# Audio tower with a router and eight experts on one Trainium2 core: w2 split chunk by chunk ahead of use, x2 turned by DVE and a trip through memory

**Profiler page.** How to read it: one execution, slowest core, us unless ns; L and a number is a source line. 1 busy time by engine, 2 the same in 40 slices (tenths; PEclk the granted TensorE clock), 3 DMA queues, 4 the chain that set the end, 5 groups by cost and what they waited for, 6 DMA issues and landing times. The chain is left out here.

```text
span 3180.9 us, 49412 instructions
## 1 busy us (share of the span) xinstructions
PE 3037.1 (95%) x16147; PEld 2548.9 (80%) x16147; DVE 2056.1 (65%) x4401; ACT 1046.8 (33%) x1932; POOL 1211.9 (38%) x1042
## 2 busy tenths in 40 slices
PE   7887599999999999999999999999889999999998
PEld 6876488888888888888888888888668888888887
DVE  6878555655655655655655655655487788778875
ACT  3564333233233233233233333233233332233232
POOL 3931122222222222222222222222257667756755
PEclk8898799999999999999999999999889999999999
DMA  4567511121121121121111111111213432333232
GB/s 126 142 177 224 183 29 29 28 57 28 28 56 29 28 51 34 28 48 37 28 43 42 28 40 45 28 38 34 72 40 86 87 72 33 86 87 69 35 59 32
DMA packets 234208, 194.77 MB, mean 61 GB/s; under 512 B 84376, under 2 KB 226162, under 8 KB 230050
## 3 DMA queue, kind: packets, MB, share of 16 engines
q1 hardware_dynamic: 208012, 158.71, 18.5%
q0 software_dynamic: 24336, 34.68, 6.8%
q10 hardware_dynamic: 1766, 0.20, 0.0%
HBM read 101.41 MB, written 92.14 MB: 61 GB/s over the span
## 5 line engine op out<-in xcount | busy, mean ns | idle before, releaser
L90 PE MATMUL ps_m<-a_hi,w_hi 128*128 128x504 f32 x2048 | 807.3, 394 | 15.0 <-DVE w_lo L881 15.0
L92 PE MATMUL ps_m<-a_hi,w_lo 128*128 128x504 f32 x2048 | 795.8, 389 | 0.0
L91 PE MATMUL ps_m<-a_lo,w_hi 128*128 128x504 f32 x2048 | 795.6, 388 | 0.0
L1027 ACT ACTIVATE relu<-ps_m,rb 128x504 f32<-128x504 f32 x512 | 349.1, 683 | 1224.2 <-PE ps_m L92 1213.9
L996 POOL CAST a_part<-a_rest 128x504 bf16<-128x504 f32 x256 | 182.5, 713 | 1401.4 <-DVE a_rest L1156 1401.4
L90 PEld LDWEIGHTS ps_m<-a_hi,w_hi 128*128 128x128 f32 x2048 | 385.3, 188 | 93.1 <-DVE w_lo L881 15.4
L1153 DVE CAST a_part<-relu 128x504 bf16<-128x504 f32 x256 | 108.3, 423 | 532.7 <-ACT relu L1027 531.1
L92 PEld LDWEIGHTS ps_m<-a_hi,w_lo 128*128 128x128 f32 x2048 | 384.9, 188 | 80.1
L91 PEld LDWEIGHTS ps_m<-a_lo,w_hi 128*128 128x128 f32 x2048 | 385.5, 188 | 75.1
L1761 PE MATMUL ps_o<-d_w,d_a_hi 128*128 128x512 f32 x1216 | 429.8, 397 | 0.0
L1658 ACT ACTIVATE d_relu<-ps_d,d_b 128x512 f32<-128x512 f32 (+1 forms) x320 | 208.8, 665 | 559.5 <-PE ps_d L92 535.3
(11 more groups left out here) (268 smaller groups left out, 4597.3 us busy)
## 6 DMA issues: line engine op xcount, KB each, us to landing
rows_scratch<-rows SPq DMA_DIRECT2D x32, 608.0 KB, 6.9
d_rows<-rows_scratch SPq DMA_DIRECT2D x7, 2432.0 KB, 8.7
w_raw<-in_L_ffn_eW SPq DMA_DIRECT2D x16, 1024.0 KB, 11.2
h_scratch<-xn SPq DMA_DIRECT2D x64, 252.0 KB
result<-c_h SPq DMA_DIRECT2D x32, 504.0 KB
c_h<-h_scratch SPq DMA_DIRECT2D x31, 504.0 KB
c_y<-y_scratch SPq DMA_DIRECT2D x31, 504.0 KB
x_in<-in_x SPq DMA_DIRECT2D x64, 224.0 KB
```

What stands on the lines that cost most here:

```text
L90: pe.matmul(out, w_hi, x_hi, start=start, stop=False)
L91: pe.matmul(out, w_hi, x_lo, start=False, stop=False)
L92: return pe.matmul(out, w_lo, x_hi, start=False, stop=stop)
L1027: act.activation(relu[:, t % RELU], ps_m[t % MM][:, 0:GT], ACT.Relu, bias=bias[:, t:t + 1]).then_inc(relu_done, 1)
```

**Timings so far.**

| what | value |
|---|---|
| median of three runs | 3174.49 us |
| profiled execution: its own time, its span | 3182.66 us, 3180.9 us |
| TensorE matmul busy, DVE, ACT, POOL | 3037.1, 2056.1, 1046.8, 1211.9 us |
| router on TensorE, first transpose to last gather | 345.6 to about 2301 us |
| TensorE from 432 to 493 us | busy 61.00 of 61.00 us, granted clock 1.00 |
| granted clock 350 to 356, 379 to 383.2 us | 0.52, 0.51 |
| last act of states on ACT; first act of router on ACT | 333.45 us; 333.73 us |
| issue of the two bias loads on SyncE's queue | 18.76 us together, from 335.87 us |
| landing of single transfers: 76 KB, 128 KB, 254 KB | 2.4, 3.2, 3.9 us |
| landing of the store of the routed rows, 608 KB | 6.3 us from 1063.75 us |

**Task.**

```python
# x: (128, 125, 256); tok convolves over time with 32 taps and applies two
# 256x256 products; attn is a long convolution per channel (a state space model)
h = tok(x, ...)
h = h + attn(layernorm(h), ...)
h = h + ffn(layernorm(h), ...)

def ffn(x, rW1, rb1, rW2, rb2, rW3, rb3, eW1, eb1, eW2, eb2):   # T = 126, C = 256, H = 1024, E = 8
    h = relu(x @ rW1 + rb1)
    h = relu(h @ rW2 + rb2)
    scales = softmax(h @ rW3 + rb3)
    topk_scales, topk_experts = top_k(scales, 2)
    # each sequence sends a token to its two experts, 19 places for each expert;
    # expert: relu(x @ eW1 + eb1) @ eW2 + eb2; the outputs are summed by scale
```

**Change tried.** Five things change together. The biases, w3 and the identity are brought or made in the states phase. In the first group, w2 is rounded by ACT and subtracted by DVE before and around the first transposes, POOL no longer takes part, and layer two waits chunk by chunk. For all groups but the first, x2 is transposed in 32x32 blocks by DVE, stored to memory, and read back by four loads in the transposed order. Groups are 512 columns wide (128 a sequence, the last two of each are padding) in place of 504. SyncE's queue stores h2 and loads the next inputs before it stores the routed rows.

```diff
+SQ = 32
+FILLED = 6
+GW = GB * P
...
 def phase_states(...)
             sp.dma_start(raw["w1"][:], A["L0_ffn_rW1"].rearrange("(k p) n -> p k n", p=P)).then_inc(raw_in, 16)
+            sp.dma_start(small["raw3"][:], A["L0_ffn_rW3"].rearrange("(k p) n -> p k n", p=P)).then_inc(small_in, 16)
+            for name, dst in (("L0_ffn_rb1", small["rb1"]), ("L0_ffn_rb2", small["rb2"])):
+                sp.dma_start(dst[:], A[name].rearrange("(k p) -> p k", p=P),
+                             allow_slow_non_contiguous=True).then_inc(small_in, 16)
+            sp.dma_start(small["rb3"][:], bass.AP(A["L0_ffn_rb3"].tensor, 0, [[0, P], [1, E]])).then_inc(small_in, 16)
             for k in range(HC):
...
+            pool.memset(small["ident"][:], 0.0).then_inc(filled, 1)
+            pool.wait_ge(filled, RING // LD + 1)
+            pool.affine_select(out=small["ident"][:], in_=small["ident"][:], compare_op=ALU.not_equal, fill=1.0, base=0,
+                               pattern=[[-1, P]], channel_multiplier=1).then_inc(filled, 1)
...
 def phase_router(...)
         def moving(name, chunks, dt=F32R, side="left"):
-            return sb(name, [P, chunks, GS], dt, side)[:, :, 0:GT]
+            return sb(name, [P, chunks, GS], dt, side)[:, :, 0:GW]
...
+        x2_blocks = x2_all[:].rearrange("p b (j s) -> p j b s", s=SQ)
+        turned = h2_all[:].rearrange("p b c -> p (b c)").rearrange("p (j b s) -> p j b s", b=GB, s=SQ)
...
+        def xT_from(g, c):
+            return ps_x[c][:, 0:GW] if isinstance(g, int) and g == 0 else xT_raw[:, c]
...
+            def move_turned(g):
+                wait(sp, turned_ready, g)
+                sp.dma_start(turned_dram.rearrange("p j n -> p (j n)"), h2_all[:].rearrange("p b c -> p (b c)"))\
+                  .then_inc(turned_moved, 16)
+                wait(sp, turned_moved, MOVED * (g - 1) + 16)
+                for j in range(P // SQ):
+                    at = slice(j * SQ, (j + 1) * SQ)
+                    src = bass.AP(turned_dram.tensor, j * GB * SQ, [[C * GB, SQ], [P * GB, CC], [C * GB * SQ, P // SQ], [1, GB * SQ]])
+                    sp.dma_start(xT_raw[at].rearrange("p c (i n) -> p c i n", i=P // SQ), src).then_inc(turned_moved, 16)
...
-            def turn(g):
+            def turn(g, more=True):
+                store_h2(g + 1)
+                if more:
+                    load(g + 2)
                 store_rows(g - 1)
-                store_h2(g + 1)
-                load(g + 2)
+                move_turned(g + 1)
...
-            for k in range(0, 6, 2):
-                w2_low(pool, k)
...
             def copy_xT(g):
-                wait(act, xT_done, g + 1)
+                if isinstance(g, int) and g == 0:
+                    act.wait_ge(xT_done, 1)
+                else:
+                    wait(act, turned_moved, MOVED * g)
                 for c in range(CC):
-                    act.copy(xT_hi[:, c], ps_x[c][:, 0:GT]).then_inc(xT_hi_ready, 1)
+                    act.copy(xT_hi[:, c], xT_from(g, c)).then_inc(xT_hi_ready, 1)
...
-                    relus(g, 0, range(4))
-                    w2_high(range(2))
-                    relus(g, 0, [4, 5])
-                    w2_high([2, 3])
-                    relus(g, 0, [6, 7])
-                    w2_high(range(4, HC))
+                    relus(g, 0, range(NT))
                     left_gone(act)
...
                 part1(g)
-                relus(g, 1, [5])
+                relus(g, 1, [5, 6])
                 if prep:
                     copy_xT(g + 1)
-                relus(g, 1, [6, 7])
+                relus(g, 1, [7])
...
                 act.copy(w["w1_hi"][:], raw["w1"][:]).then_inc(hi_done, 1)
+                w2_high([0, 1])
                 norm(0)
+                w2_high([2])
                 copy_xT(0)
+                w2_high(range(3, HC))
                 act.wait_ge(small_in, 64)
...
+            def turn_x2(g):
+                wait(dve, norm_done, GB * (g + 1))
+                wait(dve, h2_stored, 16 * (g + 1))
+                dve.transpose(turned, x2_blocks).then_inc(turned_ready, 1)
...
                 if not route:
-                    for k in (1, 3, 5, 6, 7):
+                    for k in range(6, HC):
                         w2_low(dve, k)
...
                 splits(g, 1, [4])
+                if prep:
+                    turn_x2(g + 1)
                 part2(g)
-                splits(g, 1, [5])
+                splits(g, 1, [5, 6])
                 if prep:
                     split_xT(g + 1)
-                splits(g, 1, [6, 7])
+                splits(g, 1, [7])
...
             def before():
+                dve.memset(x2_all[P - SQ:P], 0.0)
                 stats_of(0)
...
+                for k in range(2):
+                    w2_low(dve, k)
                 split_xT(0)
+                for k in range(2, 6):
+                    w2_low(dve, k)
...
                         if n_layer == 1 and t == 0:
+                            if isinstance(g, int) and g == 0:
+                                pe.wait_ge(w2_ready, k + 1)
                             wait(pe, lo_ready, g * TILES + k + 1)
...
-                    pe.wait_ge(w2_ready, HC)
-                    pe.wait_ge(consts_ready, 7)
+                    pe.wait_ge(consts_ready, 6)
...
-                layer(g, 1, [4, 5])
-                if prep:
-                    transpose_x2(g + 1)
-                layer(g, 1, [6, 7])
+                layer(g, 1, range(4, NT))
...
             def before():
-                pe.wait_ge(consts_ready, 1)
-                transpose_x2(0)
+                pe.wait_ge(filled, FILLED)
+                transpose_first()
                 pe.wait_ge(w1_ready, 1)
```

More of the change, by code:

```diff
@@ L617, in _, with phase_states @@
             turn(TURNS, conv_=False)
-def phase_states(nc, A, scratch, xn, hankel, raw, raw2_in, y_stored, h1_first, h1_first_in):
+def phase_states(nc, A, scratch, xn, hankel, raw, raw2_in, y_stored, h1_first, h1_first_in, small, small_in, filled):
     CH = 4
@@ L629, in phase_states @@
     RING = UNITS // 2
+    assert FILLED == RING // LD + 2
     assert UNITS * CH == HANKEL == CQ and SLOTS == HANKEL_SLOTS and TURNS_B == NQ
@@ L637, in phase_states @@
         slot_ready = ctx.enter_context(nc.semaphore("slot_ready"))
-        zeroed = ctx.enter_context(nc.semaphore("zeroed"))
         y_done = ctx.enter_context(nc.semaphore("y_done"))
@@ L662, in _ @@
             for n in range(0, RING, LD):
-                pool.memset(toep[TOP:T, n * CH:(n + LD) * CH, 0:TOP], 0.0).then_inc(zeroed, 1)
+                pool.memset(toep[TOP:T, n * CH:(n + LD) * CH, 0:TOP], 0.0).then_inc(filled, 1)
+            pool.wait_ge(filled, RING // LD)
+            pool.memset(small["ident"][:], 0.0).then_inc(filled, 1)
+            pool.wait_ge(filled, RING // LD + 1)
+            pool.affine_select(out=small["ident"][:], in_=small["ident"][:], compare_op=ALU.not_equal, fill=1.0, base=0,
+                               pattern=[[-1, P]], channel_multiplier=1).then_inc(filled, 1)
             for i in range(TURNS_B - 1):
@@ L698, in turn @@
                         if isinstance(i, int) and i == 0 and n < RING:
-                            pe.wait_ge(zeroed, n // LD + 1)
+                            pe.wait_ge(filled, n // LD + 1)
                         pe.wait_ge(slot_ready, i * SLOTS + n // LD + 1)
@@ L723, in _, with phase_router @@
             turn(TURNS_B - 1, quarter(TURNS_B - 1))
-def phase_router(nc, A, scratch, w, raw, raw2_in, xn, y_stored, h1_first, h1_first_in, result, d):
+def phase_router(nc, A, scratch, w, raw, raw2_in, xn, y_stored, h1_first, h1_first_in, raw3, small_in, filled, result, d):
     h1_dram, y_dram, rows_dram, meta_dram = scratch["h1"], scratch["y"], scratch["rows"], scratch["meta"]
@@ L759, in phase_router @@
         onehot = sb("onehot", [T, GB * E, CAP], BF16)
-        logT = sb("logT", [P, GT])
+        logT = sb("logT", [P, GW])
         logit = sb("logit", [T, GB, E])
@@ L771, in phase_router @@
         w["w1_lo"] = sb("w1_lo", [P, CC, HID], F32R)
-        raw3 = sb("raw3", [P, HC, E])
         h1 = sb("c_h1", [T, NQ, GB, CQ])
         y = sb("c_y", [T, NQ, GB, CQ])
-        h2 = sb("c_h2", [T, GB, C])
-        x2 = sb("c_x2", [T, GB, C])
+        h2_all = sb("c_h2", [P, GB, C])
+        x2_all = sb("c_x2", [P, GB, C])
+        h2, x2 = h2_all[0:T], x2_all[0:T]
+        x2_blocks = x2_all[:].rearrange("p b (j s) -> p j b s", s=SQ)
+        turned = h2_all[:].rearrange("p b c -> p (b c)").rearrange("p (j b s) -> p j b s", b=GB, s=SQ)
+        turned_dram = scratch["turned"]
         stats = sb("c_stats", [T, GB, 6])
@@ L784, in phase_router @@
         xT_lo = moving("xT_lo", CC)
-        sb("spare_d", [P, 576])
-        w["rb1"], w["rb2"], w["rb3"] = (sb(n, [P, size]) for n, size in (("rb1", HC), ("rb2", HC), ("rb3", E)))
+        xT_raw = sb("xT_raw", [P, CC, GW])
         a2_part = [moving(f"a2_part{n}", HC, BF16, side="right") for n in range(3)]
@@ L817, in phase_router @@
```

(69 more changed lines are left out.)

**Forecast.** TensorE was taken to bound the router. From 3174 us, 27 for the transposes and 12 at the start came off and 6 for the trip through memory were added: about 3141 us, range 3124 to 3180 us.

**Effect.** The edit saved 1.2% of the run time.

The changed kernel took 3138.99 us (median of four runs, 3135.50 to 3142.58); the kernel before, in four runs beside it, 3173.64 us. The ratio, estimated over all these runs, is 0.9882 with a 95% interval of 0.9868 to 0.9896, so the kernel is about 37 us faster (33 to 42); the two medians alone lie 34.7 us apart. The profiled execution took 3142.58 us, its span is 3140.8 us, against 3180.9 us before.

A forecast was written before the change was run, and what follows sets the result against it.

The forecast's parts named there:

- TensorE bounds the router, so what leaves its stream comes off the end: Router: TensorE shows no idle time once the first group is through, so removed work shortens the kernel.
- The 27 us forecast for the transposes: Router, thirty-one groups: each loses transposes of 0.78 us and some 0.09 us until the next matmul, about 27 us.
- Widening to 512 columns is almost free: Router matmuls: 504 columns take 0.229 us each, 512 columns in the experts 0.227 us each, so almost no cost.
- The start gains 12 us: Router's start: shorter waits for w2 and the identity, against bias loads that hold the states phase; 12 us gained.
- The wait of 15.0 us for w2: Router's start: TensorE's 15.0 us wait for the low part of w2 should go.
- the bias loads: End of the states phase: 18.76 us of queue time moves ahead of the w2 loads, holding the end by up to 8 us.
- The early identity: Router's start: some 4 us of TensorE's 12.8 us wait for the identity should go; the rest is statistics and normalization.
- The trip through memory costs 6 us: Between normalization and layer one: 12.5 us of transpose, store, loads, copy and subtraction barely fit into 13.5; 6 us lost.
- The way to the other side: Router: store and loads land 3 us late, TensorE waits 2 us in 31 groups, about 3197 us; slower by over 0.3%: 0.17.

**Why the prediction was right, and where its terms were off.**

The time was forecast as 3141 us and came out at 3138.99 us. The main cause is two gains that add: the w2 split no longer stands between the two layers of the first group, and 31 sets of transposes have left TensorE's stream, where nothing took their place. In the traces the first group is done 17.5 us sooner, 15.4 of them between the start of its layer one and of its layer two, and every later group is 0.72 us shorter, 22 us in all.

**TensorE bounds the router, so what leaves its stream comes off the end: right.** With TensorE transposing x2 in every group again and nothing sent through memory, all else as changed, a group took 60.13 us against 59.21, and the kernel 3162.18 us. The 27 us forecast for the transposes were 31 x 0.92 = 28.5 us by the traces.

**Widening to 512 columns is almost free: right in kind, not counted in size.** The 512-column matmuls keep the mean durations of the 504-column ones, 394 and 389 ns, and in long rows they start 0.227 us apart like these. The price is still 0.20 us a group, some 6 us in all, which the sum did not hold: that is how much longer a group of the kernel with TensorE's transposes put back is, 60.13 us, than one of the kernel before, 59.93. It lies behind the breaks in the stream. Averaged over the groups between 700 and 2000 us of both traces, the ten or so matmuls behind each break follow each other more slowly, and this adds up to 0.49 us a group at 504 columns and 0.66 at 512; nearly all the rest is in the short products of the logits. So the groups gained 0.92 - 0.20 = 0.72 us each and not 0.87, 22 us and not 27. The Trainium skill's page "TensorE: Matmul & The Clock Gate", section "Back-to-back issue gap", gives for the isolated matmul N / 2.4 + 2.5 ns, by which eight more columns would cost 3.3 ns each time and 240 matmuls 0.8 us a group, an estimate from that page. The same section says that in a real stream the weight loads set the spacing too. The measured 0.20 us decides, a quarter of that estimate.

**The start gains 12 us: the mechanism was right, the size too small.** The wait of 15.0 us for w2 went as forecast: from the start of layer one to the start of layer two it was 28.7 us and is 13.3. With the w2 split alone put back late, that stretch was 27.1 us and the kernel took 14.6 us longer by its ratio (3 to 26). TensorE also no longer falls to the 1.2 GHz level there: the granted clock was 0.51 in the first 4 us of layer two before and is 1.00 now, and layer two up to the logits is some 2 us shorter for it. The term that was mis-sized is the bias loads. Issued in 9.88 us, they were allowed to hold the states by 8 us; the router's first store came 3.8 us later than before, and 3.4 us earlier again when only the loads of the biases and of w3 were put back. The early identity gave 3.0 us, and not 4, from the router's first store to the first transposes; then the normalization was the wait, and its statistics begin 0.91 us later because DVE now clears the padding rows first. The identity alone was not put back, so its 3.0 us are read from the traces. Without the 0.72 us of one ordinary group, 16.8 us were gained, and not 12.

The Trainium skill's page "DMA: Bandwidth & Descriptors", section "Rules for kernel authors", says that a DMA whose last dimension is not contiguous "lowers to one descriptor per element". The trace agrees: around the two loads of 4 KB, 2048 elements together, the kernel before moved 2160 packets of 4 bytes, and in the changed kernel these loads took 9.88 us to issue, a store of 512 KB 0.34 us.

**The trip through memory costs 6 us: wrong, it cost none.** The forecast put 12.5 us of work into the 13.5 us between normalization and layer one. Its own legs left no wait, so the 6 us were an allowance that no row stood behind. The trip took 11.8 us, from the end of normalization at 1045.64 to 1057.44 us, and TensorE waited for none of the 31. The leg that was mis-sized most is the store, estimated at 4.5 us from 3.9 us for 254 KB, and measured at 2.6 us for 512 KB. The DVE transpose took 1.25 us (1.5 estimated), the loads 4.8 (4.5), copy and subtraction 3.0 (2). With a second store before the loads, which put them 2.60 us later, a group took 0.61 us more. The 1.7 us of room went first, and the subtraction ran in 1.29 us in place of 1.70, now that it no longer fell together with POOL's work. The Trainium skill's "Vector Engine (DVE) Microarchitecture Reference", section "3.8 The reshape front-end and per-opcode configuration", says that the 32x32 transpose sustains one element per cycle per lane. The trace agrees as far as it can: 1024 elements a lane took 1.25 us, 1.2 ns each; it does not show the length of a cycle.

**The way to the other side, a trip 3 us later than estimated, did not come, but its price can be read.** The forecast would have TensorE wait 2 us a group if the trip came 3 us later, and the kernel end at 3197 us. With the loads 2.60 us later a group lost 0.61 us, and that kernel, 3160.98 us, is still faster than the kernel before (ratio 0.9944).

The errors cancelled in part: -27 -12 +6 = -33 us was forecast, -22 -17 +0 = -39 us is what the traces show, and the timed ratio says -33 to -42 us. The two gains were foreseen; that the sum came within 2 us of the median is partly luck, since the groups gained 5 us less, the start 5 us more, and 6 us were added for a wait that never was. Of the five changes, the order of SyncE's queue was not undone by itself either; it stayed as changed where TensorE transposes again, and the groups were long there, so it did not make them short.

**What to carry to other kernels.**

When one engine bounds a stage without a gap, a layout change can leave its stream for slower engines and even for memory, as long as the whole detour fits between producing the data and needing it; write the detour down leg by leg and know what is to spare (here 1.7 us of 13.5). A load that every later step depends on, such as a weight split, belongs ahead of the first use and with a wait per part, because the late split with its one wait for the whole cost not only 13.16 us of idling but also the clock after it, 0.50 in the next 3.9 us. What the wait per part brings by itself was not tried; one row puts it at some 4.3 us. Moving small loads earlier pays only if they don't hold something else: here a strided load of 4 KB took 5 us of a queue that the next phase was waiting for.

**What the runs showed of the hardware.**

A store of 512 KB with 4 KB in each partition landed in 2.6 us and a load of 128 KB in 2.8 us, while 254 KB on POOL's queue took 3.9 us in the kernel before. Over these three size was a poor guide to landing; what else differs between them was not tried.

DVE and POOL were both slower in one place where they worked at the same time. The subtraction for the low part of x2, two instructions, took 1.70 us in each of the 31 groups of the changed kernel, where POOL works at the same time, and 1.29 us where it comes after POOL; POOL's cast beside it took 0.90 us in place of 0.61. In the kernel before, the same subtraction reads x2 from TensorE's accumulator PSUM and not from SBUF; it ran beside POOL too and took 1.27 us. That the source decides is a guess from these three kernels; it was not tried alone.

The phases ahead of the router, where only the experiment with the late biases differs from the changed kernel, do not take the same time in each execution. In the execution with the w2 split late, the router's first store was issued at 327.86 us, against 337.50 in the changed kernel (and 337.78 and 337.69 in those with TensorE's transposes and with the second store), with a mean granted clock of 0.93 up to there against 0.89, for the same instructions. These are the lines of the stretches (us, busy times and counts, granted clock, DMA share, GB/s), first of that kernel, then of the changed one:

```profile
0.00:327.00 327.00, 250.95 (x1874) 236.88 (x1874) 254.70 (x691) 171.77 (x324) 141.26 (x183) 0.93 0.62 175
```

```profile
0.00:337.00 337.00, 259.19 (x1874) 245.96 (x1874) 254.50 (x691) 171.45 (x324) 140.83 (x183) 0.89 0.61 169
```

The two go together; that the clock alone makes the 9.6 us was not tried. It is a reason to compare stretches inside the router, and ratios, rather than single spans.
